# The way to a fused attention and spiking-MLP loop: layer norm offsets as row products, first tiles in two pieces over two queues, weight splits in pieces

**Profiler page.** How to read it: one execution, slowest core, us unless ns; L and a number is a source line. 1 busy time by engine, 2 the same in 40 slices (tenths; PEclk the granted TensorE clock), 3 DMA queues, 4 the chain that set the end, 5 groups by cost and what they waited for, 6 DMA issues and landing times.

```text
span 1132.7 us, 19211 instructions
## 1 busy us (share of the span) xinstructions
PE 1075.9 (95%) x7117; PEld 883.7 (78%) x7117; DVE 753.0 (66%) x1137; ACT 568.9 (50%) x1069; POOL 293.9 (26%) x266
## 2 busy tenths in 40 slices
PE   2999999999999999999999999997999999999992
PEld 2987877877887887787787787775787888788991
DVE  4237777787686786777686777768434556455587
ACT  4245845763754655565574474464554333433431
POOL 1003353343433522542344335323000000000002
PEclk9889999999999999999999999998999999999996
DMA  5210201101010020020120200122520101100201
GB/s 165 94 48 1 72 2 33 52 19 32 21 49 10 24 69 0 32 70 0 32 70 0 69 0 0 33 66 69 165 90 2 37 1 38 56 1 20 75 1 56
DMA packets 31335, 47.42 MB, mean 42 GB/s; under 512 B 2241, under 2 KB 10449, under 8 KB 31297
## 3 DMA queue, kind: packets, MB, share of 16 engines
q1 hardware_dynamic: 31296, 46.91, 12.8%
HBM read 39.56 MB, written 7.34 MB: 41 GB/s over the span
## 4 chain that ended last, share of the span: by engine, by line
PE 92%; DVE 4%; DMA 1%; issue 1%; ACT 1%; SPq 0%; DVEq 0%; ACTq 0%
PE work L421 52%; PE score L742 13%; PE heads_out L541 8%; PE score L504 8%; PE score L436 2%; PE maxes L674 2%; PE maxes L526 1%; PE heads_out L553 1%; PE maxes L516 1%; DMA xin<-in_ctx 1%; PE score L421 1%; DVE relu L1440 1%; DVE on L1185 0%; PE heads_out L421 0%; DVE probs L1138 0%
## 5 line engine op out<-in xcount | busy, mean ns | idle before, releaser
L1512 POOL TENSOR_TENSOR dsum<-dsum,probs 125x448 f32<-125x448 f32 x186 | 225.2, 1211 | 14.6
L421 PE MATMUL work<-wv,xT 128*125 128x512 f32 (+1 forms) x768 | 187.1, 397 | 0.0
L421 PE MATMUL work<-xT,wk 128*128 128x488 f32 (+1 forms) x768 | 187.0, 394 | 0.0
L421 PEld LDWEIGHTS work<-wv,xT 128*125 128x125 f32 (+1 forms) x768 | 137.8, 183 | 36.8 <-issue 2.3
L421 PEld LDWEIGHTS work<-xT,wk 128*128 128x128 f32 x768 | 141.9, 191 | 30.9 <-issue 4.6
L421 PE MATMUL work<-zT,wf 128*128 128x512 f32 (+1 forms) x768 | 163.9, 364 | 1.0 <-issue 1.0
L742 PE MATMUL score<-hT,wp 128*128 128x512 f32 (+1 forms) x768 | 163.6, 363 | 0.0
L814 ACT ACTIVATE probs<-score 125x448 f32<-125x448 f32 (+1 forms) x256 | 120.0, 550 | 76.3 <-PE score L504 75.9
L1509 POOL TENSOR_TENSOR dsum<-probs 125x448 f32<-125x448 f32 x31 | 36.4, 1176 | 447.6 <-ACT probs L820 447.6
L421 PEld LDWEIGHTS work<-zT,wf 128*128 128x128 f32 x768 | 131.7, 189 | 23.8 <-issue 1.4
L742 PEld LDWEIGHTS score<-hT,wp 128*128 128x128 f32 x768 | 132.0, 189 | 22.3
(11 more groups left out here) (149 smaller groups left out, 1334.3 us busy)
## 6 DMA issues: line engine op xcount, KB each, us to landing
xin<-in_ctx SPq DMA_DIRECT2D x48, 250.0 KB
neuron<-in_L_ffn_W_fc SPq DMA_DIRECT2D x16, 256.0 KB, 4.1
neuron<-in_L_ffn_W_proj SPq DMA_DIRECT2D x16, 256.0 KB, 2.8
xin<-in_x SPq DMA_DIRECT2D x16, 224.0 KB, 9.7
xres<-in_x SPq DMA_DIRECT2D x16, 224.0 KB, 2.6
x_scratch<-xres SPq DMA_DIRECT2D x16, 224.0 KB, 2.3
zt<-x_scratch SPq DMA_DIRECT2D x3, 1024.0 KB, 6.9
fin<-x_scratch SPq DMA_DIRECT2D x3, 1024.0 KB, 5.5
```

What stands on the lines that cost most here:

```text
L421: mm = pe.matmul(bank, lhs(i, k), rhs(j, k), start=(n == 0), stop=(n == len(passes) * chunks - 1))
L1512: pool.tensor_tensor(total[0:ROWS[t]], total[0:ROWS[t]], tile(t), ALU.add).then_inc(dchain if t < TILES - 1 else dsum_done, 1)
```

**Timings so far.**

| what | before |
|---|---|
| median of 3 runs | 1133.84 us (1131.37 to 1136.26) |
| the profiled execution: its own time, and its span in the profile | 1134.52 us, 1132.7 us |
| mean granted TensorE clock | 0.983 |
| TensorE matmuls, busy share of the span | 95% |
| VectorE, ScalarE, GpSimd busy share | 66%, 50%, 26% |
| the chain that ended last, TensorE's share | 92% |

**Reference program.**

```python
# x (8, 224, 512), ctx (8, 750, 512), all float32
x = x + tanh(g_xattn) * xattn(ctx, layernorm(x))
x = x + tanh(g_ffn)   * ffn(layernorm(x))

def xattn(x, latents):                     # x is ctx here, latents is layernorm(x)
    xn = layernorm(x, gm, bm)              # (x - mu) * rsqrt(var + eps) * gm + bm
    ln = layernorm(latents, gl, bl)
    q = heads(ln @ Wq) * 8                 # 8 heads of 64
    k, v = split(concat([xn, ln], -2) @ Wkv, 2)   # 974 keys; k, v = heads(k), heads(v)
    return merge(softmax(q @ k.T) @ v) @ Wout

def ffn(x):
    y = square(relu(x @ W_fc.T)) @ W_proj.T       # 512 -> 2048 -> 512
    ...                                           # 5 steps of a spiking neuron on y; mean of spikes
```

**Patch.** The eight tiles of batch 0 are now loaded in two pieces each (112 and 13 rows, or 64 and 48), and the ScalarE queue issues tiles 2 and 3 and the four vectors. GpSimd normalises tiles 4 to 7 and fills `probs`. A weight is split in four pieces. The offset products, which had `W` as the stationary operand and two offset columns as the moving one, now have the offsets, repeated over 64 or 112 columns, as the stationary operand and `W` as the moving one; the resulting rows are copied to SBUF and four transposes turn them into columns. The product for the value rows is made once where before it was made in both forms.

```diff
 # sync engine
-            for t in range(4):
-                load_tile(0, t)
-            for i, v in enumerate((gm, bm, gl, bl)):
-                sp.dma_start(vectors[i * DC:(i + 1) * DC, :],
-                             v.rearrange("(k p) -> k p", p=P)).then_inc(vec_in, 16)
+            def first_tile(t):
+                src, cut = tile_src(0, t), first_rows(t)
+                sp.dma_start(xin[0:cut, t, :], src[0:cut, :]).then_inc(x_in[t], 16)
+                sp.dma_start(xin[cut:ROWS[t], t, :], src[cut:ROWS[t], :]).then_inc(x_in[t], 16)
+            for t in range(2):
+                first_tile(t)
             load_weight(0, Wkv[:, 0:D], staged[0])
             for t in range(4, TILES):
-                load_tile(0, t)
+                first_tile(t)
             load_weight(1, Wq, staged[1])
-            sp.wait_ge(w_lo[0], 1)
+            sp.wait_ge(w_lo[0], DC)
...
 # TensorE
-            def columns(out, w, cols):
-                for i in range(DC):
-                    at = out[:, i, :]
-                    n = 0
-                    for m, r in PASSES:
-                        for k in range(DC):
-                            mm = pe.matmul(at, w[:, m, k, i * P:(i + 1) * P], shift_in[:, r, :, k],
...
+            def row_product(w, at, ready):
+                product(heads_out[:, :], lambda i, k: offsets[:, i, k, at:at + P], lambda i, k: w[:, i, k, :], DC,
+                        passes=((0, 0), (1, 0), (0, 1))).then_inc(ready, 1)
+            def row_columns(ready, done):
+                pe.wait_ge(ready, 1)
+                for c in range(DC):
+                    mm = pe.transpose(maxes[:, c * P:(c + 1) * P], vrow[:, c * P:(c + 1) * P], ident[:, :])
+                mm.then_inc(done, 1)
+            def first_transposes(g):
+                for t in range(4 * g, 4 * g + 4):
+                    pe.wait_ge(ln_done, t + 1)
...
-            transposes(0, 0, True)
-            pe.wait_ge(w_lo[0], 1)
+            first_transposes(0)
+            pe.wait_ge(w_lo[0], DC)
             pe.wait_ge(shift_lo, 1)
-            columns(shift_bank(0), wk, 0).then_inc(k_shift_mm, 1)
-            transposes(0, 1)
+            row_product(wk, LT, k_row_mm)
+            first_transposes(1)
+            row_columns(k_row, k_shift_mm)
             keys_queries(0, 0, (0, 1), first=True)
-            pe.wait_ge(w_lo[1], 1)
+            pe.wait_ge(w_lo[1], DC)
+            row_product(wq, LT, q_row_mm)
             keys_queries(0, 0, (2,))
-            pe.wait_ge(k_shift, 1)
-            columns(shift_bank(1), wq, 1).then_inc(q_shift_mm, 1)
+            row_columns(q_row, q_shift_mm)
             keys_queries(0, 1, (0,))
...
-            columns(shift_bank(2), wv, 2).then_inc(v_shift_mm, 1)
             pe.wait_ge(dshift_done, 2)
-            product(heads_out[0:LT, :], lambda i, k: dshift_in[:, i, k, 0:LT],
-                    lambda i, k: wv[:, i, k, :], DC).then_inc(v_row_mm, 1)
+            row_product(wv, 0, v_row_mm)
             values(0, 0)
+            row_columns(v_row, v_shift_mm)
             values(0, 1)
 # ScalarE
             def split_hi(i, w):
                 act.wait_ge(w_in[i], 16)
-                act.activation(w[:, 0], staged[i], ACT.Copy,
-                               scale=QSCALE if i == 1 else 1.0).then_inc(w_hi, 1)
+                for k in range(DC):
+                    act.activation(w[:, 0, k, :], staged[i][:, k, :], ACT.Copy,
+                                   scale=QSCALE if i == 1 else 1.0).then_inc(w_hi, 1)
+            for t in range(2, 4):
+                first_tile(t)
+            for i, v in enumerate((gm, bm, gl, bl)):
+                act.dma_start(vectors[i * DC:(i + 1) * DC, :], ...
...
-            layer_norm(0, 1)
+            split_hi(1, wq)
+            take_row(k_row_mm, k_row)
...
 # VectorE
-            dve.memset(probs[64:P, :, CTX_TILES * L:], LOWEST).then_inc(pad_ready, 1)
...
 # GpSimd
+            pool.memset(probs[64:P, :, CTX_TILES * L:], LOWEST).then_inc(pad_ready, 1)
...
+            for t in range(4, TILES):
+                r = ROWS[t]
+                pool.tensor_scalar(xin[0:r, t, :], xin[0:r, t, :], rstd[0:r, t:t + 1], nmr[0:r, t:t + 1],
+                                   ALU.mult, ALU.add).then_inc(ln_done, 1)
```

More of the change, by code:

```diff
@@ L35, in flamingo_block @@
     QSCALE = float(DH) ** 0.5
+    VOFF = 96
+    HP = P // 2
     ROWS = [CT] * CTX_TILES + [LT] * 2
@@ L82, in flamingo_block @@
         shift = sb(keep, "shift", [P, 3, DC, 2])
-        shift_in = sb(keep, "shift_in", [P, 2, 2, DC], F32R)
         dshift = sb(keep, "dshift", [P, DC])
@@ L93, in flamingo_block @@
         a = ExitStack()
-        dshift_in = sb(a, "dshift_in", [P, 2, DC, P], F32R)
-        sb(a, "spare", [P, 2 * D])
+        offsets = sb(a, "offsets", [P, 2, DC, 2 * P], F32R)
         xin = sb(a, "xin", [P, TILES, D])
@@ L210, in flamingo_block @@
         v_row = sem("v_row")
+        k_row_mm = sem("k_row_mm")
+        q_row_mm = sem("q_row_mm")
+        k_row = sem("k_row")
+        q_row = sem("q_row")
         gate_ready = sem("gate_ready")
@@ L292, in tile_src, with first_rows @@
             return x[b, (t - CTX_TILES) * LT:(t - CTX_TILES + 1) * LT, :]
+        def first_rows(t):
+            return 112 if t < CTX_TILES else 64
+        both_offsets = gain[:, 1::2, :].rearrange("p v (k o) -> p v k o", o=1).to_broadcast([P, 2, DC, HP])
         NA = B
@@ L326, in load_weight @@
                 sp.dma_start(at, w.rearrange("(k p) n -> p k n", p=P)).then_inc(w_in[i], 16)
-            for t in range(4):
-                load_tile(0, t)
-            for i, v in enumerate((gm, bm, gl, bl)):
-                sp.dma_start(vectors[i * DC:(i + 1) * DC, :],
-                             v.rearrange("(k p) -> k p", p=P)).then_inc(vec_in, 16)
+            def first_tile(t):
[4 more added lines that the diff above has]
+                first_tile(t)
             load_weight(0, Wkv[:, 0:D], staged[0])
             for t in range(4, TILES):
-                load_tile(0, t)
+                first_tile(t)
             load_weight(1, Wq, staged[1])
-            sp.wait_ge(w_lo[0], 1)
+            sp.wait_ge(w_lo[0], DC)
             load_weight(2, Wkv[:, D:2 * D], staged[2])
-            sp.wait_ge(w_lo[1], 1)
+            sp.wait_ge(w_lo[1], DC)
             load_weight(3, Wout, staged[3])
@@ L666, in last_batch @@
                 out_projection(b, True)
-            def columns(out, w, cols):
-                for i in range(DC):
-                    at = out[:, i, :]
-                    n = 0
-                    for m, r in PASSES:
-                        for k in range(DC):
-                            mm = pe.matmul(at, w[:, m, k, i * P:(i + 1) * P], shift_in[:, r, :, k],
[L675 to L680, removed]
+            def row_product(w, at, ready):
[9 more added lines that the diff above has]
+                    pe.wait_ge(ln_done, t + 1)
+                    at = AT[t] - GROUP_AT[g]
+                    for k in range(DC):
+                        if g == 1 and t == 4:
+                            pe.wait_ge(xlo_done, k + 1)
+                        mm = pe.transpose(score[:, k, at:at + ROWS[t]], xin[0:ROWS[t], t, k * P:(k + 1) * P],
+                                          ident[0:ROWS[t], 0:ROWS[t]])
+                        if t == 4 * g + 3:
+                            mm.then_inc(tr_done, 1)
             pe.wait_ge(ident_ready, 4)
@@ L685, in _ @@
             pe.transpose(heads_out[:, 0:4 * DC], vectors[:, :], ident[0:4 * DC, 0:4 * DC]).then_inc(vec_mm, 1)
-            transposes(0, 0, True)
-            pe.wait_ge(w_lo[0], 1)
+            first_transposes(0)
+            pe.wait_ge(w_lo[0], DC)
             pe.wait_ge(shift_lo, 1)
-            columns(shift_bank(0), wk, 0).then_inc(k_shift_mm, 1)
-            transposes(0, 1)
+            pe.wait_ge(gain_ready, 1)
+            row_product(wk, LT, k_row_mm)
+            first_transposes(1)
+            row_columns(k_row, k_shift_mm)
             keys_queries(0, 0, (0, 1), first=True)
-            pe.wait_ge(w_lo[1], 1)
+            pe.wait_ge(w_lo[1], DC)
+            row_product(wq, LT, q_row_mm)
             keys_queries(0, 0, (2,))
-            pe.wait_ge(k_shift, 1)
-            columns(shift_bank(1), wq, 1).then_inc(q_shift_mm, 1)
+            row_columns(q_row, q_shift_mm)
             keys_queries(0, 1, (0,))
@@ L701, in _ @@
             keys_queries(0, 2, (0, 1))
-            pe.wait_ge(w_lo[2], 1)
-            pe.wait_ge(q_shift, 1)
-            columns(shift_bank(2), wv, 2).then_inc(v_shift_mm, 1)
+            pe.wait_ge(w_lo[2], DC)
             pe.wait_ge(dshift_done, 2)
-            product(heads_out[0:LT, :], lambda i, k: dshift_in[:, i, k, 0:LT],
-                    lambda i, k: wv[:, i, k, :], DC).then_inc(v_row_mm, 1)
+            row_product(wv, 0, v_row_mm)
             values(0, 0)
+            row_columns(v_row, v_shift_mm)
             values(0, 1)
@@ L716, in _ @@
             scores(0, 1, 1)
```

(101 more changed lines are left out.)

**Estimate beforehand.** The prediction took TensorE to set the end once started, after a wait on the context tiles' DMA until about 20 us. It summed 16 + 1.5 + 5 - 4, about 18 us, and expected 1115 us, between 1108 and 1125.

**After the run.** Change in run time: -2.4%.

| what | before | after |
|---|---|---|
| median | 1135.02 us (4 runs, 1131.37 to 1136.26) | 1107.49 us (4 runs, 1106.38 to 1107.98) |
| ratio after to before | | 0.9761, 95% interval 0.9736 to 0.9787 |
| the profiled execution: its own time, and its span | 1134.52 us, 1132.7 us | 1107.58 us, 1105.8 us |
| mean granted TensorE clock | 0.983 | 0.988 |

What follows compares the result with a forecast made beforehand.

Steps and rivals of the forecast that it cites:

- TensorE sets the end, one for one: Prologue: once started, TensorE runs almost unbroken, so what the prologue loses is lost from the end nearly one for one.
- Product terms, 28.6 us down to 13, a gain of 16: Prologue: three offset products and the value row, 28.6 us, become three wide products, 13 us in all; about 16 us removed.
- Clock, 1.5 us: Twelve key matmuls behind the second product, in a stretch at granted clock 0.81, gain some 1.5 us more.
- Start of the first product 5 us earlier: Prologue head: two queues should bring the first transposes and first weight split forward by about 5 us.
- 4 us given back for GpSimd's normalisation and the row copies: Prologue: TensorE waits for GpSimd's slower normalisation of the second four tiles and for row copies, some 4 us.
- The strongest way to the other side, the low clock moving into the loop: Loop: dense work starts earlier; if the low granted clock moves in and costs two per cent, about 1138 us.

**Why the prediction was right in direction and too small in size.**

The main cause of the measured 27.5 us is the form of the offset products, that is, 48 matmuls of two columns each giving way to twelve wide ones and four transposes. With them alone changed, the kernel took 1114.78 us beside 1133.68 us, a ratio of 0.9828 (0.9811 to 0.9844). The second cause is the load of the first tiles in two pieces: alone it gave 1127.77 us beside 1134.41 us, 0.9941 (0.9919 to 0.9964). With the products put back and the rest kept, the start of the loop came 7.3 us earlier than before, with the products alone 19.9 us, with all of the change 27.2 us: in these profiled executions the two parts add.

What the form gives is only in part that fewer and wider matmuls take less time. The rest is TensorE's clock. With narrow products it fell to 1.2 GHz inside the second and the third of them; with row products in the same places it stayed at 2.4 GHz. The clock records of the traces, read as the last section says, put TensorE at 1.2 GHz for 27.8 us between its first product and the loop before the change, and for 3.5 us after it. At 1.2 GHz the twelve key matmuls took 5.09 us and at 2.4 GHz 2.67, about half. By that, an estimate, some 12 of the 27.2 us come with the clock: 6.8 from the two falls, and 5.3 from the early stretch, which rests on the reading in the last section. The form at an equal clock saves 8 to 9.

The prediction was 1115 us with a range of 1108 to 1125; the time was 1107.49 us.

- **TensorE sets the end, one for one: right.** The loop started 27.2 us earlier, and from there to the end of the span the kernels need 1036.3 and 1036.6 us.
- **Product terms, 28.6 us down to 13, a gain of 16: right in size, half right in mechanism.** The three row products took 4.64, 2.79 and 2.77 us and their transposes some 0.4 us each, in all 11.5 us; 28.6 - 11.5 = 17.1 us. The prediction took this for a matter of form. The rows that it summed held the low clock already: it paid 10.40, 6.85 and 6.89 us for 48 matmuls each, and at full clock such a product is worth 5.1 to 5.2 us by the estimate in the last section.
- **Clock, 1.5 us: right for the work it named.** The twelve key matmuls behind the second product took 4.35 us, and 2.67 us after the change; 1.7 us. The larger part of what the clock cost stood in the product terms.
- **Start of the first product 5 us earlier: the mechanism was half right, the size too small.** It came 7.7 us earlier (25.01 to 17.35 us). The prediction put it down to two queues. It was the pieces: with whole tiles and two queues the first product started at 25.38 us again, with pieces and one queue at 19.01 us, with pieces and nothing else at 18.23 us. From 4 to 5 us, with only the first tiles and the small vectors on their way, the DMA engines were busy to 0.33 and moved 127 GB/s before the change; with nothing but the pieces changed it was 0.96 and 330 GB/s. While the last context tiles of 125 rows landed (18 to 22 us) the share was 0.33 again, at 123 to 125 GB/s. The Trainium skill (DMA: Bandwidth & Descriptors, "Why a DMA increments its semaphore by 16 and not by 1") states that a load issued in this way runs on the largest number of engines, 16 at most, that divides its slowest dimension: by that 5 for 125 rows and 16 for 112. The traces agree, 0.33 being near 5/16 = 0.31, and 0.96 near 1. The prediction read the DMA wait at the head of the chain and did not ask how many engines served it.
- **4 us given back for GpSimd's normalisation and the row copies: wrong, the step that failed.** About 1 us was given back. GpSimd did take 5.03 us against ScalarE's 2.93. But it worked for the most part while TensorE was in the first row product, until 21.99 us, and TensorE's waits behind that were 0.41 us for the last tile and 0.61 us for the low parts. With ScalarE normalising this group again nothing was gained: the kernel took 1108.72 us, and TensorE's waits there were 0.83 us, for a row copy that had slipped behind ScalarE's added work, and 0.48 us. TensorE did not stand idle for the row copies after the change: it had other matmuls between product and transposes.
- **The strongest way to the other side, the low clock moving into the loop: did not come.** The mean granted clock was 0.983 before and 0.988 after, and from 70 to 500 us it was 1.00. Its 1138 us charges the two per cent to the whole time; on the 1036 us behind the loop's start they are 21 us, which makes 1136.

One term was missing: the sixteen transposes of the second four tiles took 3.28 us before the change and some 1.6 us after it, 1.7 us less, which the last section puts down to the clock. With what was measured, the sum is 17.1 + 1.7 + 7.7 + 1.7 - 1.0 = 27.2 us, as the loop's start shows. The predicted terms, 16 + 1.5 + 5 - 4, make 18.5 us. Of the 8.7 us between, 3.0 are the give-back, 2.7 the start, 1.7 the transposes, 1.1 the products and 0.2 the key matmuls.

What the second queue is worth is less settled: one run with all pieces on one queue reached the loop 2.2 us later, the last piece being issued at 9.65 us instead of 6.49, and the first product in that run had a granted clock of 0.50. The Trainium skill (DMA: Bandwidth & Descriptors, "Rules for kernel authors") says that spreading DMAs over the issuing engines does not add bandwidth and only saves issue time. The run agrees that issue time is saved; it does not test the bandwidth.

**What to carry to other kernels.**

A product of a matrix with two vectors was cheaper here with the vectors, repeated, as the stationary operand and the matrix as the moving one: 12 matmuls that took 2.8 us together and four transposes that took 0.4 us stand in the place of 48 matmuls that took 6.9 us. When such a stretch is priced, look at the granted clock beside it: the narrow products and the matmuls behind them ran partly at half the clock, and that went with the form of the products. When a chain begins with a wait for a load, look at the DMA share in that stretch: at 0.33, the shape of the load was the limit, and 112 + 13 rows in place of 125 brought the first product forward by 6.8 us with nothing else changed. Work moved to a slower engine cost here only what the next engine waited: read the idle time in front of the consumer, not the busy time of the producer.

**What the runs showed of the hardware that was not expected.**

The granted clock fell though the profile shows no idle time of TensorE: while narrow products ran, 48 matmuls of two columns each, back to back. In each of the three traced kernels that hold them it fell inside the second and the third (before the change at 49.4 and 73.3 us), and with the pieces alone inside the first too. In the five with row products it fell at neither place. With the narrow products kept and the first tiles loaded early, these stretches of busy time (matmuls, weight loads, VectorE, ScalarE, GpSimd, clock, DMA share, GB/s) were recorded; the third row is the third narrow product:

```profile
38.83:46.06 7.23, 7.23 (x49) 7.23 (x48) 0.40 (x2) 0.00 (x0) 0.00 (x0) 0.70 0.27 102
46.06:51.14 5.08, 5.08 (x14) 3.70 (x14) 2.95 (x5) 2.70 (x6) 0.00 (x0) 0.50 0.01 2
64.32:69.88 5.56, 5.56 (x50) 5.56 (x49) 3.25 (x6) 0.82 (x2) 0.00 (x0) 0.93 0.00 0
```

In the first, with the narrow matmuls, the clock is between its two levels on average; in the second, with the twelve wide key matmuls, it is at 0.50, 1.2 GHz, throughout, and they took 5.09 us. With row products in the same place the clock stayed at 1.00, 2.4 GHz, and they took 2.67 us. The same 48 narrow matmuls took 7.23 us at a mean of 0.70 and 5.56 us at 0.93, and before the change 6.85 us at 0.75 and 6.89 us at 0.74. Time times clock is 5.1 to 5.2 us each time, so that is the estimate for such a product at full clock.

The record of the clock begins late. Its first entry is a rise to 2.4 GHz, at 39.16 us before the change and at 20.84 us after it; ahead of it there is no entry, and the stretches printed above show it as 1.00. The likeliest reading is that TensorE ran at 1.2 GHz until then, and the times fit it. The first narrow product lies ahead of the first entry as a whole, and took 10.40 us, twice the estimate. The sixteen transposes behind it lie there too, and took 3.28 us; with the pieces alone the same sixteen took 3.28 us in a stretch recorded at 0.50:

```profile
26.14:29.43 3.29, 3.29 (x18) 3.29 (x18) 1.43 (x4) 2.45 (x7) 0.00 (x0) 0.50 0.02 5
```

The first row product fits as well. After the change its first 3.5 us lie ahead of the first entry, and it took 4.64 us. With the row products alone the first entry is at 25.43 us, the product came at 25.83 us, wholly behind it, and took 3.02 us. With whole tiles it came at 25.38 us, the entry at 30.44 us, and it took 5.34 us. With all pieces on one queue the product stood behind the first entry, in a recorded low stretch (0.50), and took 5.49 us. Counting the time at the low clock half, the product is worth 2.7 to 3.0 us in each of the four. What made the clock rise when it did, and fall once at 18 to 19 us in two of the five kernels with row products, was not tested.
